# Merging the output projection with the quantization of the hidden rows in a transformer block on eight cores

## The diff under test

The output projection is taken out of its block ahead of the gate/up product and put into the block that quantizes h, after that product. There each tile of the projection is followed by the same tile of the quantization, so the lists of all engines interleave the two. In the projection part of the loop, the 16 matmuls, the bias add on VectorE and the store to `abuf` are as before; so are the row scale and its reciprocal. The quantization is also cut into four column chunks of 1408 and its negation goes from VectorE to ScalarE. The buffers of both are now held together; the loads and the sums are the same.

```diff
-        (block of the output projection, ahead of the gate/up block)
...
+            p = Plan()
+            LOT = [LC, LD]
+            TAF = [TA, TB, TC, TD]
+            LHR = [LB, LF]
+            TNH = [TE, TF]
...
+            for tt in range(ONT):
+                bi = tt % 2
+                t_l = p.add("sync", lambda e, tt=tt, bi=bi: e.dma_start(
+                    out=otc[bi][:], in_=otT_r[:, :, tt * 128:(tt + 1) * 128]),
+                    waits=([(sPE, pe_tok4)] if tt >= 2 else []), inc=LOT[bi], inck=16)
+                for db in range(4):
...
+                hlw = []
+                if tt >= 2:
+                    hlw = [(sACT, bq_ylast[tt - 2]), (sDVE, bq_am[tt - 2])]
+                t_hl = p.add("sync", lambda e, tt=tt, bi=bi: e.dma_start(
+                    out=hrow[bi][:], in_=h_st[tt * 128:(tt + 1) * 128, :]),
+                    waits=hlw, inc=LHR[bi], inck=16)
+                t_am = p.add("vector", lambda e, bi=bi, tt=tt: e.reduce_max(
+                    out=amh[:, bi:bi + 1], in_=hrow[bi][:], axis=AX.X,
+                    apply_absolute_value=True), waits=[(LHR[bi], t_hl)], inc=sDVE)
...
+                for c in range(4):
+                    sl = slice(c * BCW, (c + 1) * BCW)          # BCW = 1408
+                    sgw = [(LHR[bi], t_hl)]
+                    if tt >= 1:
+                        sgw.append((sDVE, bq_stt[(tt - 1, c)]))
+                    t_sg = p.add("scalar", lambda e, bi=bi, sl=sl, c=c: e.activation(
+                        out=sgh4[c][:], in_=hrow[bi][:, sl], func=AF.Sign),
+                        waits=sgw, inc=sACT)
+                    t_y = p.add("scalar", lambda e, bi=bi, sl=sl, c=c: e.activation(
+                        out=yqh4[c][:], in_=hrow[bi][:, sl], func=AF.Identity,
+                        scale=rqh[:, bi:bi + 1], bias=be_ap),
+                        waits=([(sDVE, t_r)] if c == 0 else []), inc=sACT)
...
+                    t_i = p.add("vector", lambda e, c=c: e.scalar_tensor_tensor(
+                        out=tih2[c % 2][:], in0=sgh4[c][:], scalar=al_ap,
+                        in1=yqh4[c][:], op0=ALU.mult, op1=ALU.add),
+                        waits=iw, inc=sDVE)
...
+                    t_neg = p.add("scalar", lambda e, bi=bi, sl=sl, c=c: e.activation(
+                        out=qnh[bi][:, sl], in_=tih2[c % 2][:],
+                        func=AF.Identity, scale=-1.0),
+                        waits=nw, inc=sACT)
+                bq_store[tt] = p.add("gpsimd", lambda e, tt=tt, bi=bi: e.dma_start(
+                    out=qh_st[tt * 128:(tt + 1) * 128, :], in_=qnh[bi][:]),
+                    waits=[(sACT, t_neg)], inc=TNH[bi], inck=16)
```

More of the change, by code:

```diff
@@ L694, in build_nc @@
         with contextlib.ExitStack() as es:
[L695 to L749, removed]
@@ L750, in build_nc @@
-            p.emit(nc)
-        with contextlib.ExitStack() as es:
             qxT = es.enter_context(nc.sbuf_tensor("s5_qxT", [128, 16 * OS], BF16, is_transpose_dest=True))
@@ L857, in build_nc @@
         with contextlib.ExitStack() as es:
+            wof = es.enter_context(nc.sbuf_tensor("s4_wof", [128, D], F32))
+            wob = es.enter_context(nc.sbuf_tensor("s4_wob", [128, 16 * D], BF16))
+            bob = es.enter_context(nc.sbuf_tensor("s4_bob", [128, D], F32))
+            otc = [es.enter_context(nc.sbuf_tensor(f"s4_otc{i}", [128, 16 * 128], BF16)) for i in range(2)]
+            af = [es.enter_context(nc.sbuf_tensor(f"s4_af{i}", [128, 512], F32)) for i in range(4)]
+            ps4 = [es.enter_context(nc.psum_tensor(f"s4_ps{i}", [128, 512], F32)) for i in range(4)]
@@ L858, in build_nc @@
+            BCW = 1408
             hrow = [es.enter_context(nc.sbuf_tensor(f"s5b_h{i}", [128, DFF], BF16)) for i in range(2)]
+            qnh = [es.enter_context(nc.sbuf_tensor(f"s5b_qn{i}", [128, DFF], BF16)) for i in range(2)]
+            yqh4 = [es.enter_context(nc.sbuf_tensor(f"s5b_yq{i}", [128, BCW], F32)) for i in range(4)]
+            sgh4 = [es.enter_context(nc.sbuf_tensor(f"s5b_sg{i}", [128, BCW], BF16)) for i in range(4)]
+            tih2 = [es.enter_context(nc.sbuf_tensor(f"s5b_ti{i}", [128, BCW], I32)) for i in range(2)]
@@ L859, in build_nc @@
             amh = es.enter_context(nc.sbuf_tensor("s5b_am", [128, 2], F32))
             rqh = es.enter_context(nc.sbuf_tensor("s5b_rq", [128, 2], F32))
[L861 to L864, removed]
@@ new lines, in build_nc @@
+            TAF = [TA, TB, TC, TD]
+            LHR = [LB, LF]
+            TNH = [TE, TF]
+            p.add("sync", lambda e: e.dma_start(
+                out=bob[:], in_=bass.AP(bo_t, 0, [[0, 128], [1, D]])),
+                waits=entry(), inc=LE, inck=16)
+            t_wc = 0
+            for hc in range(16):
+                t_wl = p.add("sync", lambda e, hc=hc: e.dma_start(
+                    out=wof[:], in_=wo_in[hc * 128:(hc + 1) * 128, :]),
+                    waits=([(sDVE, t_wc)] if hc > 0 else []), inc=LE, inck=16)
+                t_wc = p.add("vector", lambda e, hc=hc: e.tensor_copy(
+                    out=wob[:, hc * D:(hc + 1) * D], in_=wof[:]),
+                    waits=[(LE, t_wl)], inc=sDVE)
@@ new lines, in build_nc @@
+            otT_r = otT.rearrange("(hc p) q -> p hc q", p=128)
+            ev4 = {}
+            st4 = {}
+            pe_tok4 = 0
+            unit = 0
+            bq_ylast = {}
+            bq_am = {}
+            bq_stt = {}
+            bq_neg = {}
+            bq_store = {}
+            for tt in range(ONT):
[4 more added lines that the diff above has]
+                for db in range(4):
+                    bank = unit % 4
+                    mw = [(LOT[bi], t_l), (sDVE, t_wc)]
+                    if unit >= 4:
+                        mw.append((sDVE, ev4[unit - 4]))
+                    for hc in range(16):
+                        t_mm = p.add("tensor", lambda e, bank=bank, bi=bi, hc=hc, db=db: e.matmul(
+                            ps4[bank][:], otc[bi][:, hc * 128:(hc + 1) * 128],
+                            wob[:, hc * D + db * 512: hc * D + (db + 1) * 512],
+                            start=(hc == 0), stop=(hc == 15)),
+                            waits=(mw if hc == 0 else []), inc=(sPE if hc == 15 else None))
+                    pe_tok4 = t_mm
+                    ew = [(sPE, t_mm)]
+                    if unit >= 4:
+                        ew.append((TAF[bank], st4[unit - 4]))
+                    t_ev = p.add("vector", lambda e, bank=bank, db=db: e.tensor_tensor(
+                        out=af[bank][:], in0=ps4[bank][:],
+                        in1=bob[:, db * 512:(db + 1) * 512], op=ALU.add),
+                        waits=ew, inc=sDVE)
+                    ev4[unit] = t_ev
+                    t_st = p.add("gpsimd", lambda e, bank=bank, tt=tt, db=db: e.dma_start(
+                        out=abuf[tt * 128:(tt + 1) * 128, db * 512:(db + 1) * 512],
+                        in_=af[bank][:]), waits=[(sDVE, t_ev)], inc=TAF[bank], inck=16)
+                    st4[unit] = t_st
+                    unit += 1
+                hlw = []
[5 more added lines that the diff above has]
+                t_am = p.add("vector", lambda e, bi=bi, tt=tt: e.reduce_max(
@@ L879, in build_nc @@
                     out=amh[:, bi:bi + 1], in_=hrow[bi][:], axis=AX.X,
-                    apply_absolute_value=True), waits=[(LHR[bi], t_l)], inc=sDVE)
-                t_s = p.add("vector", lambda e, tb=tb, bi=bi: e.tensor_scalar(
-                    out=sh_all[:, tb:tb + 1], in0=amh[:, bi:bi + 1], scalar1=INV127,
+                    apply_absolute_value=True), waits=[(LHR[bi], t_hl)], inc=sDVE)
+                bq_am[tt] = t_am
+                t_s = p.add("vector", lambda e, tt=tt, bi=bi: e.tensor_scalar(
+                    out=sh_all[:, tt:tt + 1], in0=amh[:, bi:bi + 1], scalar1=INV127,
@@ L883, in build_nc @@
                     scalar2=EPS_Q, op0=ALU.mult, op1=ALU.max),
                     waits=[(sDVE, t_am)], inc=sDVE)
[L885 to L912, removed]
@@ L913, in build_nc @@
-                tq_st[bi] = t_st
+                t_r = p.add("vector", lambda e, tt=tt, bi=bi: e.reciprocal(
+                    out=rqh[:, bi:bi + 1], in_=sh_all[:, tt:tt + 1]),
+                    waits=[(sDVE, t_s)], inc=sDVE)
+                t_neg = 0
+                for c in range(4):
[10 more added lines that the diff above has]
+                        waits=([(sDVE, t_r)] if c == 0 else []), inc=sACT)
+                    bq_ylast[tt] = t_y
+                    iw = [(sACT, t_y)]
+                    if (tt, c - 2) in bq_neg or (tt - 1, c + 2) in bq_neg:
+                        prev = bq_neg.get((tt, c - 2), bq_neg.get((tt - 1, c + 2)))
+                        iw.append((sACT, prev))
+                    t_i = p.add("vector", lambda e, c=c: e.scalar_tensor_tensor(
+                        out=tih2[c % 2][:], in0=sgh4[c][:], scalar=al_ap,
+                        in1=yqh4[c][:], op0=ALU.mult, op1=ALU.add),
```

(10 more changed lines are left out.)

## What the kernel has to compute

```python
xn = _layernorm(x)
x = x + attn(xn, Wqkv, bqkv, Wo, bo) + ffn(xn, w_gate_up, w_down)

def attn(x, Wqkv, bqkv, Wo, bo):
    ...                                   # 16 heads, causal softmax
    return out @ Wo + bo                  # the output projection

def ffn(x, w_gate_up, w_down):
    xq = quant(x); w1q = quant(w_gate_up)
    gate_up = einsum('bsh,oh->bso', xq, w1q)
    h = silu(gate) * up                   # 5632 wide
    hq = quant(h)                         # per row: round(h / scale) * scale
    return einsum('bsi,oi->bso', hq, quant(w_down))
# quant: scale = max(max|row| / 127, 1e-8), values rounded to integers and clipped to +-127
```

## Where the time went without the edit

| what | us |
|---|---|
| time, median of 2 runs | 8962.29 (8894.74 to 9029.84) |
| the profiled execution's own time | 8884.03 |
| span of its slowest core (core 2) | 8882.4 |
| spans of the eight cores | 8125.7 to 8882.4 |
| TensorE busy, core 2 | 4357.3 (49% of the span) |
| VectorE busy, core 2 | 2452.5 (28%) |
| ScalarE busy, core 2 | 1945.6 (22%) |

### One profiled run, no edit

How to read it: one execution, slowest core, us unless ns; L and a number is a source line. 1 busy time by engine, 2 the same in 40 slices (tenths; PEclk the granted TensorE clock), 3 DMA queues, 4 the chain that set the end, 5 groups by cost and what they waited for, 6 DMA issues and landing times. The chain is left out here.

```text
span 8882.4 us, 59705 instructions; the slowest of 8 cores (8125.7 to 8882.4 us)
## 1 busy us (share of the span) xinstructions
PE 4357.3 (49%) x18432; PEld 1814.4 (20%) x18432; DVE 2452.5 (28%) x2655; ACT 1945.6 (22%) x2103; POOL 539.3 (6%) x964
## 2 busy tenths in 40 slices
PE   0009999821212121212113886567999970055367
PEld 0004444400000000000001222223444430022123
DVE  7400000032323232323434333112333336311011
ACT  3401121122223232323324554000000013200000
POOL 0101111100000000000000000000000000000000
PEclk9999999955556555555556998788999985578688
DMA  5544222267676767666655111334222213444543
GB/s 198 201 116 115 77 76 76 63 64 68 62 70 58 71 57 71 59 71 65 114 109 114 44 45 43 109 91 86 62 62 62 62 41 117 113 99 104 111 99 89
DMA packets 927118, 758.42 MB, mean 85 GB/s; under 512 B 730080, under 2 KB 829152, under 8 KB 894944
## 3 DMA queue, kind: packets, MB, share of 16 engines
q1 hardware_dynamic: 862176, 530.08, 38.2%
q0 software_dynamic: 64640, 224.51, 6.8%
HBM read 372.53 MB, written 224.45 MB: 67 GB/s over the span
## 5 line engine op out<-in xcount | busy, mean ns | idle before, releaser
L616 PE MATMUL s_ot<-s_pt,s_VT 128*128 128x512 bf16 x1280 | 579.4, 453 | 2204.8 <-DVE s_pt L660 1324.6
L370 PE MATMUL s_ps<-s_xnT,s_wqb 128*128 128x512 bf16 x5120 | 1107.0, 379 | 645.5 <-DVE s_wqb L358 645.5
L964 PE MATMUL s5c_pd<-s5c_w2s,s5c_qhT 128*128 128x512 bf16 x2816 | 623.6, 385 | 978.6 <-DMA s5c_sb<-s2d 978.6
L650 ACT ACTIVATE s_pt<-s_ssp 128x1024 bf16<-128x1024 f32 x640 | 646.2, 1016 | 761.4 <-PE s_ssp L646 759.4
L370 PEld LDWEIGHTS s_ps<-s_xnT,s_wqb 128*128 128x128 bf16 x5120 | 501.3, 98 | 1250.8 <-issue 648.0
L455 DVE TENSOR_REDUCE s_am<-s_wt 128x1 f32<-128x2048 f32 (+1 forms) x104 | 297.5, 2860 | 1522.7 <-DMA s_wt<-w 1522.7
L815 PE MATMUL s_pg<-s_w1g,s_qxT 128*128 128x512 bf16 x2816 | 638.8, 380 | 102.7 <-DMA s_sb1u<-s1d 102.7
L616 PEld LDWEIGHTS s_ot<-s_pt,s_VT 128*128 128x128 bf16 x1280 | 136.7, 107 | 2632.7 <-issue 2583.7
L528 ACT ACTIVATE s_qn<-s_ti 128x512 bf16<-128x512 int32 (+1 forms) x416 | 304.5, 742 | 1673.6 <-DVE s_ti L519 1672.7
L824 PE MATMUL s_pu<-s_w1u,s_qxT 128*128 128x512 bf16 x2816 | 636.5, 379 | 0.0
L624 PE MATMUL s_dn<-s_pt,ones_bb 128*128 128x512 bf16 x1280 | 585.3, 457 | 0.0
(11 more groups left out here) (83 smaller groups left out, 3165.9 us busy)
## 6 DMA issues: line engine op xcount, KB each, us to landing
s_wt<-w SPq DMA_DIRECT2D x88, 1024.0 KB, 19.9
s_x<-x SPq DMA_DIRECT2D x64, 1024.0 KB, 4.9
s_wqf<-wqkv SPq DMA_DIRECT2D x768, 64.0 KB, 2.3
w1q_st<-s_qn POOLq DMA_DIRECT2D x88, 512.0 KB, 15.5
s_wt<-w SPq DMA_DIRECT2D x16, 2816.0 KB, 26.5
kqvT<-s_kq POOLq DMA_DIRECT2D x320, 128.0 KB, 2.2
w2q_st<-s_qn POOLq DMA_DIRECT2D x16, 1408.0 KB, 16.6
h_st<-s_hb POOLq DMA_DIRECT2D x176, 128.0 KB, 2.0
```

The lines of the kernel that those rows point to most:

```text
L370: t_mm = p.add("tensor", lambda e, bank=bank, bi=bi, dc=dc, tb=tb: e.matmul(ps2[bank][:], wqb[bi][:, dc * 128:(dc + 1) * 128], xnT[:, dc * ...
L616: t = p.add("tensor", lambda e, kc=kc, nk=nk, bi=bi, pb=pb, ka=kaddr(kc): e.matmul(pot[pb][:], VT[bi][:, ka:ka + 128], ptall[:, kc * 512:( ...
L650: t_e = p.add("scalar", lambda e, sb_=sb_, kc0=kc0: e.activation(out=ptall[:, kc0 * 512:(kc0 + 2) * 512], in_=ssp[sb_][:], func=AF.Exp), w ...
L964: t_md = p.add("tensor", lambda e, di=di, bi=bi, ic=ic, tt=tt: e.matmul(pd5[di][:], qhT[:, ic * 1024 + tt * 128: ic * 1024 + (tt + 1) * 12 ...
```

## A guess before measuring

VectorE's list was taken to bound each merged tile at about 31.5 us; 112 + 16 x 31.5 + about 28 make 644 us, 216 less than now, so 8962 goes to about 8740; predicted 8735 us, range 8560 to 8840.

## On the chip

Change in run time: -2.6%.

The change made the kernel faster: the ratio of times after to before is 0.9744, with a 95% interval of 0.967 to 0.9818. The medians over all runs are 8834.35 us (8645.97 to 9028.07, 11 runs) against 8973.92 us (8894.74 to 9133.89, 10 runs); the ratio leaves out runs in which some cores ran disturbed at a lower clock. Of about 8900 us that is 228 us, with an interval of 162 to 294 (1.8 to 3.3%, so whether it is over 2% is not settled). The profiled execution took 8664.85 us, its slowest core (core 0) 8663.3 us.

The account below looks back on a forecast made before the run.

Parts of the forecast that it names:

- VectorE's list: Merged block's tile: VectorE's bias adds, maximum and four chunks sum to 30.3 us, about 31.5 with small operations and hops.
- the sum for the chunk: Quantization, each chunk after the first: negation 1.4, sign 1.5, copy 1.5 and combination 1.7 in turn, 6.1 us.
- TensorE fits beside it: Merged block: 64 matmuls a tile take 13.8 us at full clock, 27.6 at half, either fitting beside 31.5.
- The sum: Whole merged block: 112 + 16 x 31.5 + about 28 make 644 us, 216 less than now.
- the ends: Merged block outside its regular tiles: about 28 us for the cold first tile and the last store.
- the load of Wo: Start of the merged block: loading and casting Wo plus the first product stay ahead of everything, 112 us.
- the four bias adds: Projection part of each tile, on VectorE: four adds of 0.69 us, 2.8 us in the tile's sum.
- the three chunks: Quantization part of each tile: the chunks after the first, 6.1 us each, together 18.3 us.
- the allowance for small operations and hops: Each tile of the merged block: raises the summed 30.3 us to about 31.5 us.
- The rival: Merged block: roughly 14 handovers a tile at 0.3 us, not 0.1; tile 34.5, stage 692, total 8794 us; within 2%, chance 0.30.

## Review

### Why the prediction was right

**The main cause.** The kernel became faster, by 2.56%, because the projection's matmuls, which had a block of 434 us to themselves, now run while VectorE and ScalarE quantize: the two blocks of 864 us became one of 619, while the blocks on either side kept their length to within 5 us. With the same merged block run as two loops one after the other, it took 894 us, so interleaving alone is worth 275 us (the other cores showed 884 to 940 us, against 619 to 623 interleaved). With seven eighths of the projection's matmuls left out, a tile of the merged block still took 30.6 us and the block 607, so hardly any of their time shows.

The Trainium skill's "Perfetto Trace Analysis" (Optimization Strategy) says that where the most contended engine changes over a kernel, interleaving those regimes may help. The 894 against 619 us agree.

**What sets the tile.** The prediction said that VectorE's list, slowed by handovers to and from ScalarE, would set the period of a tile, 31.5 us; it was 30.6. A chunk was predicted at 6.1 us and measured at 6.0 to 6.1; that it came so close is partly luck, since errors cancelled: the sum for the chunk left out the handovers, but took the sign too long and left out that ScalarE's next operation starts before the record of the last has ended. That this chain is the bound was shown by taking it away: with the negation moved back to VectorE, ScalarE no longer waits for each combination, and a tile fell to 21.5 us on six of the eight cores and to 25.2 and 25.4 on the other two.

**TensorE fits beside it.** This was predicted from 13.8 us a tile at full and 27.6 at half clock, both under 31.5. In the merged block the granted clock was 0.79 on average, one tile's 63 recorded matmuls took 15.8 us, and TensorE then stood idle for 15. Whole tiles at half clock were not seen, so the fit at 27.6 us stays an estimate. "TensorE: Matmul & The Clock Gate" in the Trainium skill (Part 1: The HAM clock gate) says that the throttled state is the default and activity releases it; the rows agree as far as they go: 1.00 (2.4 GHz) in the gate/up product, 0.50 (1.2 GHz) in the quantization without matmuls, a mix of both levels here. With TensorE idle for half of each tile, this clock set nothing here. That depends on the slack: with the negation moved back, the two cores whose granted clock was about 0.7 instead of 0.85 had tiles 3.7 to 3.9 us longer than the other six.

**The sum.** Predicted were 644 us for the merged block: 112 to the first bias add, 16 tiles of 31.5, and 28 for the first tile's delay and the last store. It took 619. Of the 25 us between, 14 are the tile (16 x 0.9), 8 the ends (41.1 - 30.6 + 9.2 = 19.7 us instead of 28), and 2 the load of Wo. The term that was mis-sized most was the tile. Of its 0.9 us, 0.4 are the four bias adds, which took 2.4 us instead of 2.8, because one starts before the record of the last has ended; 0.1 are the three chunks (18.2 for 18.3), where the sign took 1.36 us instead of the 1.5 of a copy but the handovers ate up most of that; the rest is the allowance for small operations and hops. So the saving was 245 us by the blocks, against the 216 predicted; by the ratio of whole kernels it is 228, whose interval of 162 to 294 holds both. The length of the blocks is the better test: that the median of all runs, 8834 us, lies just inside the predicted 8560 to 8840 is partly luck, since they spread from 8646 to 9028.

**The rival.** The prediction's way to no change was that a handover between the engines costs 0.3 us instead of 0.1. In one tile of the merged block they cost 0.09 to 0.18: from a combination's end at 7246.98 us (7245.29 + 1.69) to the negation at 7247.07, and from a copy's end at 7239.01 (7237.45 + 1.56) to the combination at 7239.19. ScalarE made up for part of it, since its next operation starts 1.26 to 1.29 us after a negation or a sign that lasts 1.36 or more. A tile of 34.5 us was not reached.

**What the prediction left unsaid.** It noted that a tile gets longer than before, but not that this was a cost of the change that could be avoided. The chunked quantization alone, with the projection in its old block, took 467 us instead of 430. In the merged block the negation in ScalarE's list costs 143 us on the slowest core: with it back on VectorE the block took 476 us instead of 619 (471 to 537 over the eight cores). The change gained from its overlap and gave a part back through the new division of work. How much of that the chunks cost and how much the negation, without the merging, was not run.

### What to carry to other kernels

Where one block leaves idle an engine that another, independent block needs, interleave the two tile by tile, and take as the new period the longest chain through the in-order lists, not the fullest engine: here three engines were each half busy. An operation moved to the less busy engine can lengthen a tile when it waits there for the other engine and holds up work that could have run ahead; place it so that each engine can run a chunk ahead. Leaving it on the engine and issuing it one chunk later may do the same; that was not tried. When one chain is cut, look for the next: here it was TensorE with a load that is issued only after the last matmul of the tile before, 25 us on the cores of the lower clock.

### What was not expected of the hardware

The negation of 1408 columns from int32 to bf16 took 0.89 us on VectorE and 1.38 us on ScalarE, so the engine that the change relieved of it is the faster one for it. The merged block was the same length on all eight cores to within 4 us, where the projection by itself varied by 55 (427 to 482 us over the cores of the kernel before and of the chunked quantization alone). And the bias stores slowed beside the quantization's row traffic: their median from issue to landing went from 2.7 us to 6.5 us, at 139 GB/s over the stretch against 76 before, without anything waiting for them; with the negation moved back it was 11.1 us at 190 GB/s. That the traffic is the cause was not tested. Why attention lasts some 600 us longer on some pairs of cores was not tried.
